# Spreading a quad's query, key and value products over other half iterations of the second and third attention

### What does this kernel compute?

```python
def _L2_xattn_ref(q, kv, mem, w_q, w_kv, w_concat):
    ...
    qh = (q @ w_q).reshape(B, L, N_HEAD, D_HEAD).transpose(0, 2, 1, 3)
    kvp = c @ w_kv
    k, v = (kvp[..., :D_HEAD], kvp[..., D_HEAD:])
    attn_score = jnp.einsum('bhid,bjd->bhij', qh, k) / np.sqrt(D_HEAD)
    ...
def _L3_xattn_ref(x, encoder_output, mask, WQ, WK, WV, WO):
    ...
    q = (x @ WQ).reshape(b, s, H, DK).transpose(0, 2, 1, 3)
    k = (encoder_output @ WK).reshape(b, s, H, DK).transpose(0, 2, 1, 3)
    v = (encoder_output @ WV).reshape(b, s, H, DK).transpose(0, 2, 1, 3)
    scores = jnp.einsum('bhqd,bhkd->bhqk', q, k) / SQRT_DK
    ...
    scores = jnp.where(m != 0, NEG, scores)
    attn = jax.nn.softmax(scores, axis=-1)
    ctx = jnp.einsum('bhqk,bhkd->bqhd', attn, v).reshape(b, s, d)
    return ctx @ WO
```

### What does the change do?

The order on TensorE and ScalarE of one quad's work changes; no instruction's operands or size do, except that the four value products of a quad are issued as two and two. With c the quad, F the first and S the second half of an iteration:

| work | before | after |
|---|---|---|
| transposes of the tokens | 4c-6 F | 4c-6 F |
| query product | 4c-6 S, last | 4c-5 F, last ahead of the second scores |
| scaled queries copied (ScalarE) | 4c-5, first | 4c-5, behind the first exponential |
| key product | 4c-5 F | 4c-5 S, last |
| keys copied (ScalarE) | 4c-4, first | 4c-4, first |
| value products | 4c-3 S, all four | 4c-4 S two, 4c-3 S two |

```diff
+                def scaled_queries(c):
+                    past(act, "t_s1", 2 * (tiles + QT * (c - 1)))
+                    act.wait_ge(S("t_qp" if own else "t_xt"), (own_quads if own else 0) + c + 1)
+                    act.activation(q_all[:, c % 2, :], quad_bank(c), ACT.Copy, scale=SCORE_SCALE
+                                   ).then_inc(S("t_qa"), 1)
+
                 def iteration(t):
-                    c = quad(t, 5)
-                    if c is not None:
-                        past(act, "t_s1", 2 * (tiles + QT * (c - 1)))
-                        act.wait_ge(S("t_qp" if own else "t_xt"), (own_quads if own else 0) + c + 1)
-                        act.activation(q_all[:, c % 2, :], quad_bank(c), ACT.Copy, scale=SCORE_SCALE
-                                       ).then_inc(S("t_qa"), 1)
+                    if not own and quad(t, 5) is not None:
+                        scaled_queries(quad(t, 5))
...
                     if live(t):
                         exponentials(t, 0)
+                    if own and quad(t, 5) is not None:
+                        scaled_queries(quad(t, 5))
...
                     c = quad(t, 5)
-                    if c is not None and (own or c > 0):
+                    if own and c is not None:
+                        pe.wait_ge(S("t_xe"), own_quads + c + 1)
+                        pe.matmul(quad_bank(c), wq, xnT_quad[:, :], start=True, stop=True).then_inc(S("t_qp"), 1)
+                    if not own and c is not None and c > 0:
                         pe.wait_ge(S("t_qa"), quads + c + 1)
...
                     pair_of_scores(t, 1, t + 2, 0)
...
-                    c = quad(t, 6)
+                    c = quad(t, 5)
                     if own and c is not None:
-                        pe.wait_ge(S("t_xe"), own_quads + c + 1)
-                        pe.matmul(quad_bank(c), wq, xnT_quad[:, :], start=True, stop=True).then_inc(S("t_qp"), 1)
+                        pe.wait_ge(S("t_qa"), quads + c + 1)
+                        pe.matmul(quad_bank(c), wk, contextT[:, QT * P * c:QT * P * (c + 1)],
+                                  start=True, stop=True).then_inc(S("t_kp"), 1)
+                    c = quad(t, 4)
+                    if own and c is not None:
+                        pe.wait_ge(S("t_kn"), quads + c + 1)
+                        for j in range(QT // 2):
+                            pe.matmul(quad_bank(c)[:, j * P:(j + 1) * P], tile_of(contextT, QT * c + j), wv,
+                                      start=True, stop=True)
                     c = quad(t, 3)
                     if own and c is not None:
-                        pe.wait_ge(S("t_kn"), quads + c + 1)
-                        for j in range(QT):
+                        for j in range(QT // 2, QT):
                             m = pe.matmul(quad_bank(c)[:, j * P:(j + 1) * P], tile_of(contextT, QT * c + j), wv,
                                           start=True, stop=True)
                         m.then_inc(S("t_vp"), 1)
```

More of the change, by code:

```diff
@@ L1413, in iteration @@
                     c = quad(t, 5)
-                    if c is not None and (own or c > 0):
+                    if own and c is not None:
+                        pe.wait_ge(S("t_xe"), own_quads + c + 1)
+                        pe.matmul(quad_bank(c), wq, xnT_quad[:, :], start=True, stop=True).then_inc(S("t_qp"), 1)
+                    if not own and c is not None and c > 0:
                         pe.wait_ge(S("t_qa"), quads + c + 1)
[L1416 to L1420, removed]
-                            for j in range(QT):
-                                m = pe.matmul(bank[5][:, j * P:(j + 1) * P], tile_of(contextT, QT * c + j), wk,
-                                              start=True, stop=True)
-                            m.then_inc(S("t_kp"), 1)
+                        pe.wait_ge(S("a_ctxT"), c + 1)
+                        for j in range(QT):
+                            m = pe.matmul(bank[5][:, j * P:(j + 1) * P], tile_of(contextT, QT * c + j), wk,
+                                          start=True, stop=True)
+                        m.then_inc(S("t_kp"), 1)
                     pair_of_scores(t, 1, t + 2, 0)
```

### What does the profiler show before the change?

One profiled execution on the slowest core, in us unless ns is written; L12 is line 12 of the kernel. 1 busy time (PEld: TensorE's weight loads), 2 busy tenths in 40 slices (PEclk: granted clock), 3 DMA queues, 4 the chain that ended last, 5 costly groups with the idle time before them and its releaser, 6 DMA issues.

```text
span 1059.2 us, 29185 instructions
## 1 busy us (share of the span) xinstructions
PE 901.8 (85%) x9567; PEld 559.0 (53%) x9567; DVE 741.0 (70%) x2005; ACT 684.2 (65%) x1499; POOL 468.1 (44%) x1000
## 2 busy tenths in 40 slices
PE   3898888995768756689999998897899899999998
PEld 3644444442446523334555544697864445554698
DVE  3567777665998979967888887447537776667444
ACT  3656666554876656677777764564666677775565
POOL 5422367661215523420134443678751259885300
PEclk9999999896668957899999999999999999999999
DMA  6988677636799994000000000777820001110011
GB/s 192 156 98 95 53 98 88 81 47 137 185 131 180 179 179 66 1 1 2 3 7 12 12 14 14 199 214 195 267 65 22 2 3 41 42 43 2 12 35 35
DMA packets 300443, 84.95 MB, mean 80 GB/s; under 512 B 211929, under 2 KB 287097, under 8 KB 300314
## 3 DMA queue, kind: packets, MB, share of 16 engines
q1 hardware_dynamic: 293962, 67.11, 37.6%
q0 software_dynamic: 5488, 15.88, 4.6%
q10 hardware_dynamic: 864, 0.27, 0.1%
HBM read 50.70 MB, written 35.51 MB: 81 GB/s over the span
## 4 chain that ended last, share of the span: by engine, by line
PE 59%; DVE 22%; issue 8%; POOL 3%; ACT 3%; DMA 2%; SPq 1%; DVEq 0%; ACTq 0%; POOLq 0%
PE bank L1312 16%; DVE nmax L1783 8%; PE bank L1344 6%; PE bank L1434 3%; PE bank L1636 3%; PE bank L1326 3%; PE bank L1666 3%; PE bank L1674 3%; PE bank L1624 3%; DVE small L1965 2%; PE bank L1315 2%; PE bank L1443 2%; PE bank L1302 2%; DVE stats L1713 2%; DVE q_one L1997 1%
## 5 line engine op out<-in xcount | busy, mean ns | idle before, releaser
L1783 DVE TENSOR_REDUCE nmax<-bank 128x8 f32<-128x1024 f32 x192 | 234.7, 1222 | 124.2 <-PE bank L1315 122.7
L986 ACT ACTIVATE probs_space<-bank 128x1024 f32<-128x1024 f32 x192 | 196.5, 1023 | 149.0 <-PE bank L1326 148.1
L1312 PE MATMUL bank<-q_one,k_all 32*128 32x512 f32 x768 | 216.8, 633 | 30.4 <-DVE nmax L1783 26.7
L1315 PE MATMUL bank<-k_one,q_all 32*128 32x512 f32 x768 | 216.1, 636 | 2.2 <-DVE nmax L1783 0.9
L1344 PEld LDWEIGHTS bank<-probs_space,vals 128*32 128x32 f32 x3072 | 72.8, 110 | 122.3 <-issue 121.9
L1344 PE MATMUL bank<-probs_space,vals 128*32 128x128 f32 x3072 | 125.0, 281 | 0.0
L1312 PEld LDWEIGHTS bank<-q_one,k_all 32*128 32x128 f32 x768 | 61.9, 184 | 59.5 <-issue 55.5
L747 POOL CAST nmax_parts<-nmax 128x16 bf16<-128x16 f32 x64 | 12.6, 196 | 159.6 <-DVE nmax L1783 143.9
L996 ACT ACTIVATE k_one<-k_all,one_head 128x512 f32<-128x512 f32 x96 | 68.9, 722 | 20.8 <-DVE k_all L1807 19.3
L648 POOL TENSOR_TENSOR var_b<-stats 128x8 f32<-128x8 f32 (+3 forms) x32 | 6.8, 213 | 169.6 <-DVE stats L1713 168.2
L1326 PE MATMUL bank<-nmax_one,ones_bf 12*128 12x512 bf16 x384 | 78.4, 380 | 0.0
(11 more groups left out here) (300 smaller groups left out, 2213.5 us busy)
## 6 DMA issues: line engine op xcount, KB each, us to landing
expert_rows<-zeros SPq DMA_DIRECT2D x8, 2322.0 KB, 34.3
context<-expert_w SPq DMA_DIRECT2D x31, 322.0 KB
k_one<-expert_w SPq DMA_DIRECT2D x15, 322.0 KB
late<-_L_ffn_down_weights_dram POOLq DMA_DIRECT2D x9, 512.0 KB, 5.2
late<-in_L_ffn_up_weights_dram POOLq DMA_DIRECT2D x9, 512.0 KB, 3.9
q_one<-expert_rows SPq DMA_DIRECT2D x46, 64.5 KB
q_scratch<-late SPq DMA_DIRECT2D x8, 256.0 KB
v_scratch<-moe_w SPq DMA_DIRECT2D x8, 256.0 KB
```

What stands on the lines that cost most here:

```text
L986: act.activation(probs[:, 2 * g:2 * g + 2, :, :].rearrange("k g i q -> k (g i q)"), bank_pair[1][:, :, :].rearrange("k g f -> k (g f)"), A ...
L1312: pe.matmul(bank[2 + s], group(k_all, u, 2 * g + s), group(q_one, u, 2 * g + s), start=not masked, stop=False)
L1315: m = pe.matmul(bank[s], group(q_all, v, 2 * f + s), group(k_one, v, 2 * f + s), start=not masked, stop=True)
L1783: dve.tensor_reduce(nmax[:, u % 2, 0, :].rearrange("q (g i) -> q g i", i=HG)[:, 2 * g:2 * g + 2, :], bank_pair[0][:, :, :].rearrange("q g ...
```

### How long did it take before?

| | before |
|---|---|
| time, median of 3 runs | 1068.98 us (1066.32 to 1071.27) |
| the profiled execution: its time, span | 1060.93 us, 1059.2 us |
| TensorE (PE) busy over the span | 901.8 us, 85% |
| VectorE (DVE) / ScalarE (ACT) busy | 741.0 us, 70% / 684.2 us, 65% |
| query product, line 1461 | 32 records of 593 ns (two for one product) |
| key product, line 1417 | 32 records of 620 ns (two for one product) |
| value products, line 1466 | 128 records of 275 ns (eight for one quad) |
| copy of the query product, line 1010 | 24, 597 ns each |
| span 500 to 530 us (second attention) | PE 28.70 of 30 us busy |
| span 880 to 910 us (third attention) | PE 29.09 of 30 us busy |

### What happened to the run time?

The kernel now needs 0.91% more time.

The changed kernel takes 1076.50 us (median of 7 runs, 1067.97 to 1080.33) against 1066.32 us (7 runs, 1063.29 to 1071.27) for the kernel before: ratio 1.0091, 95% interval 1.0054 to 1.0129, so it is 6 to 14 us slower. The profiled execution took 1067.97 us with a span of 1066.2 us, 7.0 us more than the span of before, at the same mean granted clock (0.942 against 0.94).

What follows compares the result with a forecast made beforehand. TensorE was taken to set the pace in both attentions, its row-maximum waits capping the gain at some 15 us. Hidden value products and ScalarE's delay summed as -3 + 1.5, about -1.5 us: 1067.5 us, range 1063 to 1072.

Steps and rivals of the forecast that it cites:

- the bookkeeping by halves: TensorE's halves in both attentions: no work removed, counts of halves with a product unchanged, only two value products newly placed.
- That TensorE sets the pace: Both attentions: TensorE stays almost gapless and its only recorded waits are for the row maximum.
- The waits for the row maximum: TensorE, 8.2 us in one attention and 7.0 us in the other; at most some 15 us to gain.
- ScalarE in iteration 4c-5: Scaled queries delay the second exponential about 1.2 us; 0.1 to 0.3 us wait per quad, third attention, 1 to 2 us.
- The value products: Split over two second halves: up to 0.25 us more hidden per quad, 2 to 4 us at best, less in second attention.
- The key product in a second half: Iteration 4c-5, second half: the key product was to make it about 0.75 us longer.
- The prediction's way to 1074 us: ScalarE's delay reaching TensorE in both attentions by 0.5 us per quad; slower outcomes had chance 0.08.

### Why was the prediction wrong?

The prediction was 1067.5 us, within 0.5% of before; the kernel takes 1076.50 us, ratio 1.0091. In what follows, F and S are the first and second half of an iteration of TensorE, each from its first score matmul to that of the next half, and 4c-6 to 4c-3 are the iterations ahead of quad c that hold the quad's products. The main cause: the query product, about 0.9 us of TensorE, used to run at the end of 4c-6 S while ScalarE finished a late exponential and VectorE worked down a queue that ends in six routing operations. Moved away, it left both in the open. With the exponential of 4c-6, the scaled queries of 4c-5 and the routing operations reordered, and TensorE's order left as changed, the kernel took 1067.23 us against 1065.36 us (ratio 1.0010, 0.9979 to 1.0040): of 10.2 us above the kernel before, 1.9 us were left.

**The step that failed** was the bookkeeping by halves: no work is removed, as many first halves and second halves hold a product as before, so only the split of the value products is new. It took for granted that a half which loses a product falls back to the length of an empty one, 2.80 us in the third attention. It fell from 3.55 to 3.40 us. There ScalarE had three copies, a normalisation and two masked queries (1.34 us) ahead of the second exponential, which began at 918.52 without any wait and ended 0.20 us before TensorE's next half. In the kernel before, the exponential was just as late, but TensorE was busy with the query product, so no wait was on record. With that exponential put ahead of the masked queries the half took 2.80 us: 0.60 us per quad were this. In the second attention the half did fall, from 3.58 to 2.86 us, but the next one rose from 3.24 to 3.84 us, because VectorE's six routing operations stood ahead of its row maximum. They had stood there before, and the maximum had ended this half then too (it ended at 540.07, the next scores began at 540.21), but the longer half ahead had given VectorE more time. With them put behind the maximum, that half took 3.19 us: 0.65 us per quad.

The pair of halves shows it best. Before, 4c-6 S and 4c-5 F held two products in 6.82 us, in either attention. After, they hold one, in 6.70 and 6.68 us. The product taken out gave back 0.12 to 0.14 us, and 4c-5 S, which got the key product, grew by 0.96 us in the second attention and by 1.12 us in the third, of which 0.37 us was ScalarE's lateness.

**That TensorE sets the pace** did not hold for every half. In the third attention of the kernel before, 4c-5 S held none: its exponential ended 2.36 us and its row maximum 2.38 us behind the first scores, and the next scores came at 2.78 us, 0.42 us behind the exponential. Where the exponential was late in the changed kernel, the next scores came 0.42 us behind it too. So in the third attention the way from the scores over ScalarE or VectorE to the next scores sets the length of such a half, although TensorE is recorded as busy for most of it. The waits for the row maximum, 8.2 and 7.0 us (one more of 0.9 us in the third attention was left out), were taken as a bound on what could be gained, and nothing was asked about what they would become. The lateness of another engine that a busy TensorE covers appears in no list of waits.

**ScalarE in iteration 4c-5** was the right mechanism, put too small: the exponential behind the scaled queries was to start about 1.2 us later while the key product gives the half 0.75 us, which leaves 0.45 us, and yet 0.1 to 0.3 us per quad were put down, without a reason for the rest. As 4c-5 S had already ended with its exponential, there was nothing to cover it. The exponential started 1.11 us later, and the half was 0.37 us longer in the third attention than its work needed (with the scaled queries behind the small copies it was 3.53 us instead of 3.90 us). In the second attention the exponential was in time.

**The value products** were said to hide up to 0.25 us more per quad when split. With the split alone a quad was 0.12 us shorter in the third attention and 0.33 us in the second, and the kernel took 1064.04 us against 1066.22 us (ratio 0.9973, 0.9943 to 1.0002). So the second attention, which was to gain less, gained more. There VectorE's row maximum had come late in 4c-3 F and ended that half at 3.02 us; with two value products in the half ahead it was in time, and 4c-3 F took 2.62 us. It is the main cause with the other sign: work put in where another engine is late.

**The key product in a second half** was said to cost what the query product had cost there, 0.75 us. Without ScalarE's lateness it did: 3.53 us against 2.78 us in the third attention. In the second it cost 0.96 us, which is what the query product had cost in 4c-6 S there (3.58 us, and 2.62 us when nothing is late).

The terms close in the third attention: 0.60 + 0.37 - 0.11 = 0.86 us per quad, measured 25.33 - 24.46 = 0.87 us. In the second they are 0.24 (the exponential of 4c-6, 2.86 - 2.62 us) + 0.65 - 0.36 (the four halves 4c-4 and 4c-3) - 0.05 (the three halves with the products moved and nothing late, 9.44 us against 9.49 us) = 0.48 us, measured 0.49 us. The prediction's way to 1074 us, half a microsecond per quad in both attentions, came near these sizes, but by ScalarE's delay in 4c-5 alone, which cost nothing in the second attention. The profiled executions differ by 7.0 us in all, 2.3 and 3.6 us of it within the two attentions; the medians differ by 10.2 us. The 3 us between lie within the spread of executions and have no cause shown here.

The Trainium skill, "Perfetto Trace Analysis", section "Optimization Strategy", says to find the gaps on the engine that is optimised and what blocks it there. The trace agrees for the kernel after, where the gaps of 0.66 and 0.32 us led to the exponentials. For the kernel before the same search shows no such gap in those halves, although the lateness was there, under a product. The same page, section "Optimizing Scalar/DVE Operations", says that engines which aren't saturated can still cause bubbles on others; here ScalarE was 64% busy and held TensorE up by its order alone.

### What carries over to other kernels?

Before a piece of work is moved out of a stretch, look at when the other engines finish there, not only at the waits of the engine that sets the pace: an instruction that starts without a wait, behind its own engine's queue, and ends later than the stretch would without that work, is a cost that the work covers. So add up the stretch anew for each engine, and order each in-order queue by what is needed first; here three reorderings on ScalarE and VectorE, none of which changed an operation, took back some 8 of 10 us. Look at the last pass too: the routing operations were moved to the next iteration for every quad, and the last quad's expert choice began 2 us later by it, with no row maximum to be gained. Test parts of a composite change one by one: the split of the value products was its good part.

### What did the runs show of the hardware?

One kernel's executions vary with the granted clock, without any change of its own: 23 runs of the kernel before took 1057.74 to 1073.57 us, with mean granted clocks between 0.922 and 0.941, the lower ones mostly in the longer executions. In the traces the granted clock is either full or half, which is 2.4 or 1.2 GHz, and the stretches at the lower level do not lie in the same places in every execution. Two traces whose quads in the second attention differ by only 0.04 us (24.69 and 24.65 us) show what one costs: 189.13 us for that attention with one such stretch of 3.4 us in it (TensorE had been busy for 8.9 of the 11 us before it), 187.25 us with none. So differences of 2 us in this kernel are read from halves at the full clock rather than from a few executions' times. The Trainium skill, "TensorE: Matmul & The Clock Gate", section "What's actually happening", gives 1.2 GHz as the idle level and calls the level binary, which agrees with the two levels seen here.
